# Softmax normalised after the product with v, whole-tile q and k splits placed by DMA, row normalisation on another engine, and new instruction orders

**Profiler page.** One profiled execution on the slowest core, in us unless ns is written; L12 is line 12 of the kernel. 1 busy time (PEld: TensorE's weight loads), 2 busy tenths in 40 slices (PEclk: granted clock), 3 DMA queues, 4 the chain that ended last, 5 costly groups with the idle time before them and its releaser, 6 DMA issues.

```text
span 161.0 us, 2362 instructions; the slowest of 8 cores (158.7 to 161.0 us)
## 1 busy us (share of the span) xinstructions
PE 144.4 (90%) x752; PEld 114.6 (71%) x752; DVE 115.5 (72%) x272; ACT 107.5 (67%) x210; POOL 71.1 (44%) x87
## 2 busy tenths in 40 slices
PE   6563987999999977999976899999999999999992
PEld 2153855878886755789865678888988898888891
DVE  5665879999899998999999994542977582542043
ACT  3112869999799999999677779837217447963132
POOL 2525859779796679465363456004470000000000
PEclk9985589999999999999999999999999999999999
DMA  3999033000000044000000000000000001000003
GB/s 112 243 196 252 13 113 150 4 2 2 0 0 4 0 113 149 0 0 4 0 0 0 0 0 4 0 2 0 0 6 0 0 32 65 0 4 33 0 0 130
DMA packets 6510, 6.58 MB, mean 41 GB/s; under 512 B 481, under 2 KB 6242, under 8 KB 6498
## 3 DMA queue, kind: packets, MB, share of 16 engines
q1 hardware_dynamic: 6498, 6.43, 13.9%
HBM read 5.38 MB, written 1.05 MB: 40 GB/s over the span
## 4 chain that ended last, share of the span: by engine, by line
PE 51%; DVE 17%; ACT 13%; issue 7%; DMA 6%; POOL 2%; SPq 2%; DVEq 0%; POOLq 0%; ACTq 0%
PE work_ps L517 23%; PE score_ps L693 7%; PE pT_ps L693 7%; DMA w_raw<-in_w_qkv 6%; DVE probs L1003 5%; ACT probs L794 4%; ACT pT_hi L761 3%; ACT qk L761 3%; PE pT_ps L637 3%; PE work_ps L710 2%; DVE pT_lo L915 2%; PE o_ps L652 2%; PE o_ps L651 2%; DVE wqkv_split L915 2%; DVE normed L942 2%
## 5 line engine op out<-in xcount | busy, mean ns | idle before, releaser
L1167 POOL TENSOR_TENSOR probs<-probs,inv_total 128x512 f32<-128x512 f32 x26 | 27.0, 1043 | 12.3 <-DVE inv_total L1010 12.3
L794 ACT ACTIVATE probs<-probs,shift 128x512 f32<-128x512 f32 x32 | 22.9, 715 | 1.4 <-DVE shift L1003 1.3
L915 DVE TENSOR_TENSOR pT_lo<-pT_ps,pT_hi 128x512 fp32r<-128x512 f32 x32 | 21.9, 683 | 2.6 <-ACT pT_hi L761 2.5
L637 PE MATMUL pT_ps<-ident,probs 128*128 128x128 f32 x128 | 19.6, 275 | 4.5 <-DVE pT_lo L915 3.4
L637 PEld LDWEIGHTS pT_ps<-ident,probs 128*128 128x128 f32 x128 | 14.9, 140 | 11.2 <-issue 4.6
L1003 DVE CUSTOM_DVE_ANT_0 probs<-score_ps,mask 128x512 f32<-128x512 f32 x32 | 21.6, 678 | 1.4 <-PE score_ps L627 1.1
L915 DVE TENSOR_TENSOR wqkv_split<-hid,qk 128x512 fp32r<-128x512 f32 x16 | 12.2, 765 | 13.9 <-ACT qk L761 13.9
L761 ACT ACTIVATE pT_hi<-pT_ps 128x512 fp32r<-128x512 f32 x32 | 18.9, 592 | 3.1 <-PE pT_ps L637 2.8
L517 PE MATMUL work_ps<-xT_hi,wqkv_split 128*128 128x512 f32 (+1 forms) x40 | 14.3, 428 | 2.7 <-DVE xT_lo L915 2.7
L853 ACT ACTIVATE hid<-work_ps,cols 128x512 f32<-128x512 f32 x16 | 10.9, 684 | 8.2 <-PE work_ps L517 7.9
L626 PE MATMUL score_ps<-qk 128*128 128x512 f32 x32 | 14.6, 457 | 1.9 <-DVE shift L1003 0.9
(11 more groups left out here) (117 smaller groups left out, 355.5 us busy)
## 6 DMA issues: line engine op xcount, KB each, us to landing
w_raw<-in_w_fc SPq DMA_DIRECT2D x2, 1024.0 KB, 5.9
x_rows<-in_x SPq DMA_DIRECT2D x4, 256.0 KB, 6.3
w_raw<-in_w_qkv SPq DMA_DIRECT2D x3, 256.0 KB, 9.3
hid<-in_w_sq SPq DMA_DIRECT2D x1, 768.0 KB, 8.2
adj_words<-in_adj SPq DMA_DIRECT2D x2, 256.0 KB, 7.1
out<-mask SPq DMA_DIRECT2D x4, 128.0 KB, 1.7
out<-n_rows SPq DMA_DIRECT2D x4, 128.0 KB, 1.8
bo_rows<-in_b_o SPq DMA_DIRECT2D x1, 128.0 KB, 7.6
```

The lines of the kernel that those rows point to most:

```text
L637: last = nc.tensor.transpose(ps[:, c * P:(c + 1) * P], probs[:, g % RING, c * P:(c + 1) * P], ident[:])
L794: A(probs[:, i, :], probs[:, i, :], ACT.Exp, bias=shift[:, i:i + 1], scale=-1.0, accum_out=total[:, i:i + 1]).then_inc(exp_done, 1)
L915: V.tensor_tensor(dst, src, f32(hi), ALU.subtract).then_inc(done, 1)
L1167: G.tensor_tensor(probs[:, i, :], probs[:, i, :], inv_total[:, i:i + 1].broadcast_to([P, TOKENS]), ALU.mult).then_inc(probs_done["pool"], 1)
```

**Old kernel.**

| what | value |
|---|---|
| time, median of 3 | 162.13 us (161.29 to 162.16) |
| profiled execution: its time / span of its slowest core | 162.72 us / 161.0 us |
| spans of the eight cores | 158.7 to 161.0 us |
| busy: PE, DVE, ACT, POOL | 144.4, 115.5, 107.5, 71.1 us |
| chain that ended last, by engine | PE 51%, DVE 17%, ACT 13%, issue 7%, DMA 6%, POOL 2% |

**Computes.**

```python
# x: (16, 512, 256) f32, adj: (16, 512, 512) bool; 4 heads of 64; 8 experts, hidden 1024
def gnn(x, adj):
    q, k, v = (split_heads(x @ w) for w in (Wq, Wk, Wv))
    sim = einsum('bhid,bhjd->bhij', q, k) * 64 ** -0.5
    attn = softmax(where(adj[:, None], sim, neg), axis=-1)
    out = einsum('bhij,bhjd->bhid', attn, v)
    return merge_heads(out) @ Wo + bo
def ffn(x):
    normed = (x - mean) / sqrt(var + 1e-05) * ln_g + ln_b
    x_attn = normed @ attn_w.T + attn_b + x
    h = gelu(x_attn @ fc1_w[e].T + fc1_b[e])
    y = h @ fc2_w[e].T + fc2_b[e]
    return gelu(y @ next_w.T + next_b)
x = x + gnn(layernorm(x), adj)
x = x + ffn(layernorm(x))
```

**Modification.** The tile of probabilities is no longer divided. The four totals of each of two heads are inverted at once (invert_totals), GpSimd spreads them to 128x(4x128) (widen_inv), TensorE transposes them into a bank (inv_transposes), and VectorE multiplies the transposed output of the pair of heads by them (scale_o). From the second pair of heads on, q and k are split as whole 128x512 tiles into scratch tiles and twelve DMAs for each pair put them in place. GpSimd takes over the normalisation of rows from VectorE, except that of batch 0's first LayerNorm. The slots are replaced by one flat order for each engine, the ring of probability tiles goes from 8 to 7, and the loads of fc1 and fc2 take places in SP's order.

```diff
-DIVIDER = (
-    'pool', 'dve', 'pool', 'pool',
...
+PE_ORDER = [
+    ('xT', 0, 0), ('xT', 0, 1), ('first', 0, 0), ('first', 0, 1), ('qk', 0, 2), ('scores', 0, 0),
+    ('scores', 0, 1), ('qk', 0, 3), ('scores', 0, 2), ('scores', 0, 3), ('turn', 0, 0), ('turn', 0, 1),
+    ('scores', 0, 4), ('scores', 0, 5), ('v', 0, 0), ('turn', 0, 2), ('v', 0, 1), ('xT', 1, 0),
+    ('turn', 0, 3), ('turn', 0, 4), ('xT', 1, 1), ('scores', 0, 6), ('scores', 0, 7), ('shift', 0, 0),
...
+    ('wo', 0, 1), ('turn', 1, 6), ('scores', 1, 10), ('values', 1, 0), ('scores', 1, 11), ('turn', 1, 7),
+    ('turn', 1, 8), ('scores', 1, 12), ('scores', 1, 13), ('nT', 0, 0), ('nT', 0, 1), ('turn', 1, 9),
+    ('values', 1, 1), ('scores', 1, 14), ('yT', 0, 0), ('turn', 1, 10), ('scores', 1, 15), ('yT', 0, 1),
+    ('attn', 0, 0), ('turn', 1, 11), ('attn', 0, 1), ('inv', 1, 0), ('turn', 1, 12), ('values', 1, 2),
...
+DVE_ORDER = [
+    ('stats1', 0, 0), ('normx', 0, 0), ('stats1', 0, 1), ('normx', 0, 1), ('x', 0, 0), ('wqkv', 0, 0),
+    ('x', 0, 1), ('stats1', 1, 0), ('stats1', 1, 1), ('wqkv', 0, 1), ('k0', 0, 0), ('q0', 0, 0),
...
+POOL_ORDER = [
+    ('roots1', 0, 0), ('roots1', 0, 1), ('xbo', 0, 0), ('masks', 0, 0), ('roots1', 1, 0), ('normx', 1, 0),
+    ('roots1', 1, 1), ('normx', 1, 1), ('inv', 0, 0), ('fc1', 0, 0), ('wsq', 0, 0), ('masks', 1, 0),
+    ('fc1', 0, 1), ('o', 0, 0), ('inv', 0, 1), ('fc1', 0, 2), ('fc1', 0, 3), ('o', 0, 1),
+    ('wsq', 0, 2), ('roots2', 0, 0), ('normn', 0, 0), ('roots2', 0, 1), ('normn', 0, 1), ('xbo', 1, 0),
+    ('normy', 0, 0), ('normy', 0, 1), ('inv', 1, 0), ('o', 1, 0), ('fc2', 0, 0), ('inv', 1, 1),
+    ('fc2', 0, 1), ('fc2', 0, 2), ('o', 1, 1), ('fc2', 0, 3), ('roots2', 1, 0), ('normy', 1, 0),
+    ('normn', 1, 0), ('roots2', 1, 1), ('normn', 1, 1), ('normy', 1, 1),
+]
...
-    RING = 8
+    RING = 7
     HID_RING = 3
     W_PARTS = 4
     HALF = QT // 2
-    LAG_TURN, LAG_SPLIT = 3, 4
-    AHEAD_SCORES, AHEAD_MASK = 3, 2
+    Q_MOVES, K_MOVES = 4, 8
...
-        total = sb("total", [P, RING])
-        inv_total = sb("inv_total", [P, RING])
+        total = sb("total", [P, 2, 2, QT])
+        inv_total = sb("inv_total", [P, 2, 2, QT])
+        inv_wide = sb("inv_wide", [P, QT, 2, DH])
...
+        q_pair_hi, q_pair_lo = aT_hi[:, 0, :], aT_lo[:, 0, :]
+        k_pair_hi, k_pair_lo = aT_hi[:, 1, :], aT_lo[:, 1, :]
...
+            def move_q_hi(b, pair):
+                sp.wait_ge(q_pair_hi_done, later_pair(b, pair) + 1)
+                for r in range(2):
+                    sp.dma_start(f32(q_stack[0:DH, 2 * pair + r, :]), f32(q_pair_hi[DH * r:DH * (r + 1), :])).then_inc(q_moved, 16)
...
+            def move_k(stack, src, pair):
+                for r in range(2):
+                    for rows in (slice(0, DH), slice(DH, 2 * DH)):
+                        sp.dma_start(f32(stack[rows, 2 * pair + r, :]), f32(src[DH * r:DH * (r + 1), :])).then_inc(k_moved, 16)
+            def move_k_hi(b, pair):
+                sp.wait_ge(k_pair_hi_done, later_pair(b, pair) + 1)
+                move_k(k_stack, k_pair_hi, pair)
...
-                if t == 0:
-                    pe.wait_ge(q_lo_done, at(HEADS, b, h))
-                    pe.wait_ge(k_lo_done, at(HEADS, b, h))
+                if t == 0 and b == 0 and h < 2:
+                    pe.wait_ge(k_lo_done, h + 1)
+                    pe.wait_ge(q_lo_done, h + 1)
                 if g == 0:
                     pe.wait_ge(k_zeroed, 2)
+                if t == 0 and h % 2 == 0 and (b, h) != (0, 0):
+                    pairs = later_pair(b, h // 2) + 1
+                    pe.wait_ge(q_moved, 16 * Q_MOVES * pairs)
+                    pe.wait_ge(k_moved, 16 * K_MOVES * pairs)
...
-            def prob_transposes(g):
-                pe.wait_ge(*divided(g))
+            def prob_transposes(b, k):
+                g = TILES * b + k
+                pe.wait_ge(exp_done, g + 1)
...
+            def inv_transposes(b, pair):
+                n = PAIRS * b + pair
+                ps = take_bank("inv", b, pair)
+                pe.wait_ge(inv_widened, n + 1)
+                for t in range(QT):
+                    last = nc.tensor.transpose(ps[:, t * P:(t + 1) * P], inv_wide[:, t].rearrange("p r d -> p (r d)"), ident[:])
+                last.then_inc(inv_ready, 1)
...
-            def q_high(b, h):
+            def first_q_high(b, h):
                 own, _ = head_rows(h)
-                act.wait_ge(*qk_made(b, h // 2 * 2))
-                copy(q_stack[own, h, :], bank_of("qk", b, h // 2 * 2)[own, :], q_hi_done)
-            def k_high(b, h):
+                act.wait_ge(first_ready[1], 1)
+                copy(q_stack[own, h, :], bank_of("first", 0, 1)[own, :], q_hi_done)
+            def first_k_high(b, h):
                 own, other = head_rows(h)
-                act.wait_ge(*qk_made(b, h // 2 * 2 + 1))
+                act.wait_ge(first_ready[0], 1)
                 for rows in (own, other):
-                    copy(k_stack[rows, h, :], bank_of("qk", b, h // 2 * 2 + 1)[own, :], k_hi_done)
...
+            def q_high(b, pair):
+                n = later_pair(b, pair)
+                act.wait_ge(*qk_made(b, 2 * pair))
+                if n > 0:
+                    act.wait_ge(q_moved, 16 * Q_MOVES * n)
+                copy(q_pair_hi, bank_of("qk", b, 2 * pair)[:], q_pair_hi_done)
...
-                  accum_out=total[:, i:i + 1]).then_inc(exp_done, 1)
-            def divide(g):
-                i = g % RING
-                act.wait_ge(inv_done, g + 1)
-                A(probs[:, i, :], probs[:, i, :], ACT.Copy, scale=inv_total[:, i:i + 1]).then_inc(probs_done["act"], 1)
-            def prob_hi(g):
...
             def o_hi(b, pair):
-                act.wait_ge(o_added, at(HEADS, b, 2 * pair + 1))
+                act.wait_ge(o_scaled, at(PAIRS, b, pair))
...
-            def scale_rows(b, u, which, dst, part, done):
-                for t in range(HALF * u, HALF * (u + 1)):
-                    V.tensor_scalar(dst[:, t, :], x_rows[:, b, t, :], moments[:, which, t, 0:1],
-                                    rstd[:, which, part, t:t + 1], ALU.subtract, ALU.mult).then_inc(done, 1)
             def normalise_x(b, u):
                 dve.wait_ge(rstd_done[LN1], at(2, b, u))
-                if b > 0 and u == 0:
-                    dve.wait_ge(xT_ready, at(2, b - 1, 1))
-                scale_rows(b, u, LN1, normed, 0, xn_done)
...
+            def q_low(b, pair):
+                dve.wait_ge(q_pair_hi_done, later_pair(b, pair) + 1)
+                low_part(q_pair_lo, bank_of("qk", b, 2 * pair)[:], q_pair_hi, q_pair_lo_done)
...
-            def invert_total(g):
-                i = g % RING
-                dve.wait_ge(exp_done, g + 1)
-                V.reciprocal(inv_total[:, i:i + 1], total[:, i:i + 1]).then_inc(inv_done, 1)
-            def divide(g):
-                i = g % RING
-                dve.wait_ge(inv_done, g + 1)
-                V.tensor_scalar(probs[:, i, :], probs[:, i, :], inv_total[:, i:i + 1], None,
-                                ALU.mult).then_inc(probs_done["dve"], 1)
-            def prob_lo(g):
+            def invert_totals(b, pair):
+                n = PAIRS * b + pair
+                dve.wait_ge(exp_done, 2 * QT * (n + 1))
+                if n >= 2:
+                    dve.wait_ge(inv_widened, n - 1)
+                V.reciprocal(inv_total[:, n % 2], total[:, n % 2]).then_inc(inv_done, 1)
+            def scale_o(b, pair):
+                n = PAIRS * b + pair
+                dve.wait_ge(inv_ready, n + 1)
+                dve.wait_ge(o_added, at(HEADS, b, 2 * pair + 1))
+                V.tensor_tensor(o_f32[:], bank_of("inv", b, pair)[:], o_f32[:], ALU.mult).then_inc(o_scaled, 1)
...
-            def divide(g):
-                i = g % RING
-                pool.wait_ge(inv_done, g + 1)
-                G.tensor_tensor(probs[:, i, :], probs[:, i, :], inv_total[:, i:i + 1].broadcast_to([P, TOKENS]),
-                                ALU.mult).then_inc(probs_done["pool"], 1)
+            def scale_rows(b, t, which, dst, part, done):
+                G.tensor_scalar(dst[:, t, :], x_rows[:, b, t, :], moments[:, 2 * b + which, t, 0:1],
+                                rstd[:, 2 * b + which, part, t:t + 1], ALU.subtract, ALU.mult).then_inc(done, 1)
+            def widen_inv(b, pair):
+                n = PAIRS * b + pair
+                pool.wait_ge(inv_done, n + 1)
+                if n > 0:
+                    pool.wait_ge(inv_ready, n)
+                G.tensor_copy(inv_wide[:], inv_total[:, n % 2].rearrange("p r t -> p t r").unsqueeze(3).broadcast_to([P, QT, 2, DH]))                    .then_inc(inv_widened, 1)
+            def normalise_x(b, u):
+                pool.wait_ge(rstd_done[LN1], at(2, b, u))
+                if u == 0:
+                    pool.wait_ge(xT_ready, at(2, b - 1, 1))
+                for t in range(HALF * u, HALF * (u + 1)):
+                    scale_rows(b, t, LN1, normed, 0, xn_done[b])
...
```

(179 more changed lines are left out.)

279 lines of the change are left out of this document (86 added, 193 removed), and 32 rows, old and new, of tables (DVE_ORDER, DVE_STEPS, PE_ORDER, PE_STEPS).

**Estimate beforehand.** The prediction took VectorE and ScalarE to set the pace from 20 to 90 us and PE's products from 90 us on. Of some 13 us freeable, about 6 would reach the end: 162.1 - 6 = 156 us, range 151.5 to 161.5.

**Effect.** Run time went up by 5.3%.

The changed kernel takes 170.59 us (median of 4, 169.92 to 173.23) against 161.83 us (median of 4): a ratio of 1.0531, with a 95% interval of 1.0478 to 1.0584. It is 5.3% slower, on every core (spans of 165.8 to 168.9 us against 158.7 to 161.0). The run of 173.23 us fell in a slower state of the chip, with spans of up to 171.5 us on the cores of one die, and the ratio leaves it out.

What follows compares the result with a forecast made beforehand.

Steps and rivals of the forecast that it cites:

- its way to the other side: GpSimd's slower normalisation delays transposes at batch 0's second LayerNorm, late fc2 splits hold PE: 164 us; slower 0.10.
- pure relief: From 20 to 90 us, ten normalisations leave VectorE, counted as 4.5 us less work there.
- The stretch from 90 us on should stay as long: From 90 us on PE is full (64.92 of 65 us); the change takes nothing from its products.
- the feared case: Late normalisation on GpSimd at batch 0's second LayerNorm and late fc2 splits hold PE: 164 us; slower 0.10.
- VectorE loses 12 us and ScalarE 10 in the stretch from 20 to 90 us: From 20 to 90 us, work moved or dropped leaves VectorE 12 us less net and ScalarE 10 us less.
- Half of some 13 us, about 6, reaches the end: From 20 to 90 us, lighter VectorE and ScalarE could free 13 us; half, about 6, was expected to shorten the kernel.
- The moves of q and k should cost little: Moves of q and k run several tiles ahead of their use, so should cost little; no size given.

**Why the prediction was wrong.**

**The main cause, which the prediction had only as its way to the other side.** It forecast 156 us and the kernel took 170.6. It counted the row blocks of normalisation that leave VectorE as pure relief (ten of them, 4.5 us, in the stretch from 20 to 90 us), and gave no term of its sum to what they would take on GpSimd. The sixteen row blocks of the second LayerNorm take 1.22 us each there against 0.41 on VectorE, and lie on the path from the attention's result to the next products, where TensorE can only follow. TensorE waited 10.9 us for them (7.9 and 3.0), in two holes at about 74 to 86 and 121 to 127 us, and ran at half clock behind each, at a cost of about 3.6 us by the spacing of its passes. With these blocks alone put back on VectorE the kernel took 160.55 us, 0.9971 of the kernel before (0.9951 to 0.999): 9 to 10 us of the time are theirs, more than the whole loss of 5.3%. That is less than the 14.5 us of waits and low clock together, as other waits come in their place, one of 2.6 us among them. The kernel before with these blocks alone on GpSimd took 184.54 us, 14.5% more.

Putting the blocks back on VectorE took away their price on GpSimd and their place in GpSimd's list at once. By an estimate from the timeline of the changed kernel, up to some 4.8 of the 10.9 us come from that place: an addition of 2.39 us stands ahead of the first batch's last four blocks, and two blocks, 2.44 us together, which TensorE wants only later, stand ahead of the second batch's. Whether a better order on GpSimd would have won back a part is open, as no run tried it.

The prediction named this mechanism as the strongest way to be slower, but for the first batch only, put it at 164 us and gave slower a chance of 0.10. No row of the profile priced that form on GpSimd; the nearest ones (1.04 us for a 128x512 scaling, 0.62 for a 128x512 mask) would have given 0.3 to 0.5 us for half as many elements, and it took 1.22.

The GPSIMD Engine Reference of the Trainium skill, section Engine selection, advises VectorE for elementwise work and puts GpSimd some 2x slower with two inputs and roughly at line rate with one. For this form, one tile and two values per partition, the trace shows 3.0x (1.22 against 0.41 us), and the measurement decides.

**The stretch from 90 us on should stay as long.** The prediction held that the change takes nothing from the products there. This step fell with the first: four n and four y blocks of the second batch are on GpSimd in this half, and the second hole is the 4.6 us that TensorE waited for n. In the changed kernel PE was busy 60.35 of the 65 us from 90 on, in place of 64.92, at a clock of 0.94. With the blocks back on VectorE it was 64.22 at 1.00. The splits of the second layer's weights (fc2) on GpSimd, the other part of the feared case, were not what TensorE waited for.

**VectorE loses 12 us and ScalarE 10 in the stretch from 20 to 90 us.** Right in the main. VectorE went from 65.52 to 55.73 us there (9.8 less) and ScalarE from 62.76 to 51.39 (11.4 less), in all from 115.5 to 101.8 and from 107.5 to 97.6.

**Half of some 13 us, about 6, reaches the end.** The 13 us were what a lighter VectorE and ScalarE could free from 20 to 90 us, and the half was a guess without a row behind it. This term was mis-sized as well. With the row blocks back on VectorE the stretch had 61.81 us of VectorE's work (3.7 less than before) and 53.45 of ScalarE's (9.3 less), and the kernel was only 0.3% faster than before, 0.7 us. Freed time of two loaded engines was taken for time of the chain. The tile's scores, mask, exponential, transposes and splits still follow each other through TensorE's in-order list, and that list now waits at new points: 1.7 us in two waits for moved q and k, and 2.6 us for a mask step held behind one row block that took 2.44 us beside GpSimd's addition. Leaving out the second batch's moves gave 1 to 3 us, with a part of the computation left out; the 2.6 us were not taken away, and the rest is open.

**The moves of q and k should cost little.** The sum had no term for them, and they are not free: in the kernel with the row blocks back on VectorE, leaving out the 24 moves of the second batch gave 159.37 us, 1 to 3 us less. But the whole-tile splits that need them are worth more. With q and k split in place by half tiles the changed kernel took 175.49 us in place of 170.6, and with the row blocks on VectorE 166.22 in place of 160.55: whole-tile splits with their moves are worth about 5 us net in these orders. That also means that the rest of the change (totals applied after the product with v, batch 1's first LayerNorm on GpSimd, the flat orders, which were laid out for whole-tile splits) stands at 2.6% slower than before when q and k are split in place. Which of these three costs it was not separated.

**What to carry to other kernels.**

Price every instruction that changes its engine in its exact form on the new engine, and lay the sum of a whole group along the path that waits for it: sixteen blocks that cost VectorE 6.5 us cost GpSimd 19.5 us, and TensorE 10.9 us of waits. Where work stands between two stages of the engine that sets the pace, as this normalisation does, ask first how soon its result is needed, and only then how busy the engine is: here it was better on VectorE, the busier of the two. If it has to move, look at what stands ahead of it in the new engine's list. And relief of busy engines is a gain only as far as the chain of waits, and not their busy share, is shown to shrink: here 9.3 us less on ScalarE and 3.7 on VectorE, in a stretch that they seemed to bound, gave 0.7 us.

**What the runs showed of the hardware.**

A tensor_scalar with two values per partition and 128x256 f32 took 1.22 us on GpSimd (median of 20, one of them 1.49), whereas a 128x512 copy took 0.61 us there: four times as long for each element.

A 0.41 us row block on VectorE took 2.44 us when it started at 75.11 us, just behind a 128x1024 addition of two SBUF tiles on GpSimd (75.05 to 77.41 us). Every core of that run has one such block, of 2.44 or 2.45 us. In the kernel before, a block that started at 84.59 us, beside a 1.13 us scaling on GpSimd from 84.44 on, took 1.13 us. The Trainium skill, SBUF — State Buffer, section SBUF: two separate sides, says that VectorE in a two-port mode and GpSimd hold a shared pair of ports exclusively, and that the later one blocks for the whole instruction. This record agrees with it for the addition and the scaling; that it was the cause was not tested by moving the addition, and no row shows the mode in which the block ran. It was not so beside every instruction of GpSimd: two blocks from 73.78 us on took 0.73 us together, though GpSimd had a 1.03 us root of 128x4 under way from 74.05.
